# Second attention layer: exponent shift, row sums and clip moved between ScalarE and VectorE, steps reordered, batch loop written out

### What does this kernel compute?

```
s = clip(x @ Ws, -32, 32)                 # per head and token, 64 slots
z = cumlogsumexp(s, time); g = exp(z[t-1] - z[t]); p = exp(s - z)
hk[t] = hk[t-1] * g + k[t] p[t]^T ;  ok[t] = (q[t] / 8) @ hk[t]
pv = softmax(ok over the 64 slots)
hv[t] = hv[t-1] * g + p[t] v[t]^T ;  o[t] = pv[t] @ hv[t]
o = o * rsqrt(mean(o^2) + eps) * g_norm * silu(x @ Wg) ; return o @ Wo
```

### What was edited?

The clip of `s` is now done on the exponents, between exp(-32) and exp(32): ScalarE reads the PSUM bank and writes `et`, VectorE clips it in place, and the bank is free when ScalarE has read it. Queries are negated, so the softmax's maximum becomes a minimum; ScalarE then takes the exponent straight from PSUM with that minimum as bias, in eight instructions of 64 slots, each also giving its row sum; VectorE's subtraction and its sum of rows are gone. `sum_states` is split in two, with the value states later, and the steps of the three engines have another order. TensorE's loop over batches is written out.

```diff
 
             def act_project_steps(it, j):
 
-                def queries_and_keys():
+                def queries():
                     act.wait_ge(q_done, it + 1)
-                    nc.scalar.activation(q_[j], ps[:, 0, :], ACT.Copy, scale=DK ** -0.5 / W_SCALE).then_inc(q_ready, 1)
+                    nc.scalar.activation(q_[j], ps[:, 0, :], ACT.Copy, scale=-DK ** -0.5 / W_SCALE).then_inc(q_ready, 1)
+
+                def keys():
                     act.wait_ge(k_done, it + 1)
                     nc.scalar.activation(kt_[j], ps[:, 1, :], ACT.Copy, scale=1 / W_SCALE).then_inc(k_ready, 1)
 
                 def gates():
 
-                    act.wait_ge(s_clipped, it + 1)
-                    nc.scalar.activation(et[j], clipped, ACT.Exp, scale=1 / W_SCALE).then_inc(e_ready, 1)
+                    act.wait_ge(s_done, primed(it + 1))
+                    nc.scalar.activation(et[j], ps[:, 0, :], ACT.Exp, scale=1 / W_SCALE).then_inc(s_read, 1)
 
                 def values(c):
...
-                return [queries_and_keys, gates] + [values(c) for c in range(NCH)]
...
                 act.wait_ge(e_turned, it + 1)
                 nc.scalar.copy(etok.rearrange("p c n -> p (c n)"), ps[:, turned + 1, :]).then_inc(etok_ready, 1)
 
-            def act_squares1(it):
-                act.wait_ge(o_done, it + 1)
-                for c in range(NCH):
+            def act_squares1(it, chunks):
+                if chunks[0] == 0:
+                    act.wait_ge(o_done, it + 1)
+                for c in chunks:
                     for h in range(2):
                         last = nc.scalar.activation(og[:, c, h, :], ps[:, 6 + h, c * DV:(c + 1) * DV],
                                                     ACT.Square, accum_out=ssq1[:, 2 * c + h:2 * c + h + 1])
-                last.then_inc(ssq1_ready, 1)
+                if chunks[-1] == NCH - 1:
+                    last.then_inc(ssq1_ready, 1)
+
+            def act_softmax(j, chunks):
+
+                turned = 4 - 2 * j
+                for c in chunks:
+                    for g in (2 * c, 2 * c + 1):
+                        w = slice(g * 64, (g + 1) * 64)
+                        last = nc.scalar.activation(pv[:, w], ps[:, turned + 1, w], ACT.Exp, bias=top[:, g:g + 1],
+                                                    scale=-1.0, accum_out=total[:, g:g + 1])
+                    last.then_inc(pv_ready, 1)
 
             def act_pair(it, p, j, nxt, before, turn_x=None, last_pair=False):
 
                 if turn_x:
                     turn_x()
                 if before:
-                    act_squares1(it - 1)
+                    act_squares1(it - 1, range(NCH) if turn_x else (0, 1))
                 if nxt:
                     nxt[0]()
+                if before and not turn_x:
+                    act_squares1(it - 1, (2, 3))
+                if nxt:
+                    nxt[1]()
                 if not before:
                     act_keep_tokens(it, j)
                 if nxt:
-                    nxt[1]()
-                act.wait_ge(shifted_ready, it + 1)
-                nc.scalar.activation(pv, shifted, ACT.Exp).then_inc(pv_ready, 1)
-                if nxt:
                     nxt[2]()
                     nxt[3]()
+                act.wait_ge(top_ready, it + 1)
+                act_softmax(j, (0, 1))
+                if nxt:
+                    nxt[4]()
+                act_softmax(j, (2, 3))
                 if before:
                     act_keep_o(it - 1, p - 1)
                 if nxt:
-                    nxt[4]()
                     nxt[5]()
+                    nxt[6]()
                 if not last_pair:
                     act_keep_tokens(it + 1, 1 - j)
...
 
             def dve_project_steps(it, j):
                 def clip():
-                    dve.wait_ge(s_done, primed(it + 1))
-                    dve.wait_ge(e_ready, primed(it))
-                    nc.vector.tensor_scalar(clipped, ps[:, 0, :], CLAMP * W_SCALE, -CLAMP * W_SCALE, ALU.min, ALU.max).then_inc(s_clipped, 1)
+                    dve.wait_ge(s_read, it + 1)
+                    nc.vector.tensor_scalar(et[j], et[j], math.exp(CLAMP), math.exp(-CLAMP), ALU.min, ALU.max).then_inc(e_ready, 1)
 
...
+                        nc.vector.tensor_copy(state_v[:, 0, :], step).then_inc(statev_ready, 1)
                     else:
                         dve.wait_ge(statev_ready, it * 3 + c)
-                        nc.vector.tensor_tensor(state_v[:, c, :], ps[:, bank, c * 128:(c + 1) * 128], state_v[:, c - 1, :],
-                                                ALU.add).then_inc(statev_ready, 1)
+                        nc.vector.tensor_tensor(state_v[:, c, :], step, state_v[:, c - 1, :], ALU.add).then_inc(statev_ready, 1)
 
             def dve_pair(it, p, j, nxt, before, turn_x=None, between=None):
 
                 turned = 4 - 2 * j
                 if turn_x:
                     turn_x()
-                if before:
+                    sum_key_states(it, j)
                     variance1(it - 1)
-                sum_states(it, j)
-                if before:
-                    norm_and_gate(it - 1, 1 - j, (0,))
-                elif nxt:
-                    nxt[0]()
+                else:
+                    if before:
+                        variance1(it - 1)
+                    sum_key_states(it, j)
+                    if before:
+                        norm_and_gate(it - 1, 1 - j, (0, 1))
 
                 dve.wait_ge(ok_done, it + 1)
                 dve.wait_ge(cinv_ready, primed(it + 1))
                 nc.vector.tensor_tensor(okn, ps[:, turned, :], cinv, ALU.mult).then_inc(okn_ready, 1)
+                if turn_x:
+                    norm_and_gate(it - 1, 1 - j, (0, 1))
                 if before:
-                    norm_and_gate(it - 1, 1 - j, (1,))
-                    if nxt:
-                        nxt[0]()
+                    norm_and_gate(it - 1, 1 - j, (2, 3))
                 if between:
                     between()
 
                 dve.wait_ge(ok_turned, it + 1)
-                nc.vector.reduce_max(top, ps[:, turned + 1, :].rearrange("p (g m) -> p g m", m=64), axis=AX.X).then_inc(top_ready, 1)
-                dve.wait_ge(top_ready, it + 1)
-                nc.vector.tensor_tensor(shifted.rearrange("p (g m) -> p g m", m=64),
-                                        ps[:, turned + 1, :].rearrange("p (g m) -> p g m", m=64),
-                                        top.unsqueeze(2).to_broadcast([128, 8, 64]), ALU.subtract).then_inc(shifted_ready, 1)
-                if before:
-                    norm_and_gate(it - 1, 1 - j, (2, 3))
+                nc.vector.tensor_reduce(top, ps[:, turned + 1, :].rearrange("p (g m) -> p g m", m=64), axis=AX.X,
+                                        op=ALU.min).then_inc(top_ready, 1)
                 if nxt:
                     dve.wait_ge(og_ready, primed(it))
                     nxt[1]()
+                    nxt[0]()
+                    running_sum_first(it + 1, 1 - j)
+                    nxt[2]()
+                sum_value_states(it, j)
                 dve.wait_ge(pv_turned, it + 1)
                 nc.vector.tensor_tensor(pc, ps[:, turned, :], cinv, ALU.mult).then_inc(pc_ready, 1)
-                if nxt:
-                    nxt[2]()
-                dve.wait_ge(pv_ready, it + 1)
-                dve.wait_ge(total2_ready, primed(it))
-                nc.vector.reduce_sum(total, pv.rearrange("p (g m) -> p g m", m=64), axis=AX.X).then_inc(total_ready, 1)
-                if nxt:
-                    running_sum_first(it + 1, 1 - j)
                 if before:
                     keep_o_low(it - 1, p - 1)
+                if nxt:
+                    nxt[3]()
                 dve.wait_ge(b_done, it + 1)
                 bank = 2 + 2 * j
                 for h in range(2):
                     nc.vector.tensor_tensor(am[j][:, h], ps[:, bank + h, :].rearrange("p (a t) -> p a t", t=TOK), mask_head,
                                             ALU.mult).then_inc(b_masked, 1)
-                dve.wait_ge(total_ready, it + 1)
+                dve.wait_ge(pv_ready, (it + 1) * NCH)
+                dve.wait_ge(total2_ready, primed(it))
                 dve.wait_ge(var1_ready, primed(it))
                 nc.vector.scalar_tensor_tensor(total2, total, GNORM_EPS * W_SCALE ** 2, total, ALU.mult, ALU.mult).then_inc(total2_ready, 1)
                 if nxt:
                     mask_scores(it + 1, 1 - j)
-                    nxt[3]()
+                    nxt[4]()
                     running_sum_second(it + 1, 1 - j)
-                    nxt[4]()
                     inverse_sum(it + 1)
 
...
 
             nc.vector.memset(state_k, 0.0)
             first = dve_project_steps(0, 0)
+            first[1]()
             first[0]()
-            first[1]()
             first[2]()
...
                     ok_before(it, j)
                     nxt[1]()
                     nxt[2]()
-                elif before:
```

(72 more changed lines are left out.)

### Where does the old version spend its time?

The page is one execution under the profiler, slowest core; times in us unless marked ns, Lnnn a source line. Parts: engine busy times, 40 slices in busy tenths (PEclk is TensorE's granted clock), DMA queues, the critical chain, the costliest instruction groups (busy, mean ns, idle before and its releaser), DMA issues.

```text
span 1243.3 us, 23480 instructions
## 1 busy us (share of the span) xinstructions
PE 1100.4 (89%) x8763; PEld 696.7 (56%) x8776; DVE 903.2 (73%) x1762; ACT 556.4 (45%) x1369; POOL 88.3 (7%) x61
## 2 busy tenths in 40 slices
PE   5767988875689999999999999999999997979997
PEld 3522233332356666856666856666866666736664
DVE  3875567778679898479898479888488988275544
ACT  3766887864234444134444134444134443133332
POOL 1100000000130101000101000100000010000000
PEclk9879999897799999999999999999999998999999
DMA  2401001010200000000000000000000003000000
GB/s 67 192 34 64 1 31 59 19 60 0 85 1 1 0 0 18 2 2 1 0 0 17 2 2 1 0 0 1 2 1 2 0 0 123 1 17 1 34 34 35
DMA packets 7410, 28.26 MB, mean 23 GB/s; under 512 B 1585, under 2 KB 2097, under 8 KB 6449
## 3 DMA queue, kind: packets, MB, share of 16 engines
q1 hardware_dynamic: 7344, 27.35, 6.0%
HBM read 21.05 MB, written 2.10 MB: 19 GB/s over the span
## 4 chain that ended last, share of the span: by engine, by line
issue 78%; PE 9%; DVE 8%; ACT 2%; POOL 1%; DMA 1%; POOLq 0%; DVEq 0%; ACTq 0%; SPq 0%
PE ps L1206 2%; ACT region_b_sb L432 2%; PE ps L1196 2%; PE ps L1263 1%; DVE region_b_sb L746 1%; PE ps L1230 1%; PE ps L1246 1%; DVE region_a_sb L771 1%; DMA region_b_sb<-in_w_out 1%; DVE region_b_sb L764 1%; DVE x_sb L256 1%; DVE bn_sb L240 1%; PE ps L1214 1%; DVE region_b_sb L766 1%; POOL ln_rstd_sb L233 0%
## 5 line engine op out<-in xcount | busy, mean ns | idle before, releaser
L1381 PE MATMUL ps<-region_a_sb 128*128 (+1 forms) x768 | 183.9, 382 | 21.3 <-DVE region_b_sb L878 19.8
L1366 PE MATMUL ps<-region_a_sb 128*128 128x512 f16 x576 | 136.2, 382 | 8.7 <-issue 3.3
L432 ACT ACTIVATE region_b_sb<-ps 128x1024 f32<-128x1024 f32 x128 | 123.2, 1027 | 28.6 <-PE ps L1196 28.5
L1381 PEld LDWEIGHTS ps<-region_a_sb 128*128 128x128 f16 x768 | 71.6, 98 | 100.4 <-issue 19.7
L513 ACT ACTIVATE region_b_sb<-ps 128x256 f32<-128x256 f32 x128 | 48.6, 380 | 132.9 <-PE ps L1381 132.9
L905 DVE RECIPROCAL region_b_sb<-region_b_sb 128x512 f32<-128x512 f32 x32 | 107.1, 3346 | 0.0
L373 POOL TENSOR_TENSOR region_b_sb<-region_b_sb,half_sb 128x8 f32<-128x8 f32 x32 | 52.4, 1638 | 591.0 <-DVE region_b_sb L910 591.0
L1366 PEld LDWEIGHTS ps<-region_a_sb 128*128 (+1 forms) x576 | 53.8, 98 | 69.4 <-issue 11.8
L1623 PE MATMUL ps<-region_b_sb,region_a_sb 128*128 128x512 f16 x384 | 85.4, 384 | 4.9 <-DVE region_b_sb L1115 4.8
L1546 PE MATMUL ps<-w_out_sb,region_b_sb 128*128 128x256 f16 x768 | 85.1, 273 | 0.0
L537 ACT ACTIVATE region_a_sb<-ps 128x128 f32<-128x128 f32 x256 | 66.6, 292 | 33.7 <-PE ps L1536 33.7
(11 more groups left out here) (169 smaller groups left out, 2037.6 us busy)
## 6 DMA issues: line engine op xcount, KB each, us to landing
w_out_sb<-in_w_all SPq DMA_DIRECT2D x16, 448.0 KB, 4.0
xs_sb<-x_sb SPq DMA_DIRECT2D x8, 512.0 KB, 3.7
region_b_sb<-in_w_ff SPq DMA_DIRECT2D x3, 1024.0 KB, 4.9
region_b_sb<-in_x_t SPq DMA_DIRECT2D x4, 512.0 KB, 3.5
x_sb<-in_x SPq DMA_DIRECT2D x1, 2048.0 KB, 7.7
region_b_sb<-in_w_out SPq DMA_DIRECT2D x1, 2048.0 KB, 8.6
region_a_sb<-in_w_ug SPq DMA_DIRECT2D x1, 2048.0 KB, 8.0
out_x<-x_sb SPq DMA_DIRECT2D x4, 512.0 KB, 2.6
```

Of the source, the lines that this page charges most:

```text
L432: nc.scalar.activation(probs[:, s % 4], ps[:, 2 * (s % 2):2 * (s % 2) + 2, :], ACT.Exp).then_inc(exp_done, 1)
L1366: last = nc.tensor.matmul(ps[:, bank, :], columns_of(w, k, p, n * 128, 128), xp[:, k, :], start=(i == 0), stop=(i == len(products) - 1))
L1381: last = nc.tensor.matmul(ps[:, c % 2, :], xp[:, k, c * TOK:(c + 1) * TOK], columns_of(w, k, p, QKS, VG), start=(i == 0), stop=(i == len(p ...
```

### What were the times without the change?

| What | Value |
|---|---|
| median of three runs | 1246.56 us (1244.22 to 1246.86) |
| profiled execution, its own time | 1245.12 us |
| span of the profiled execution | 1243.3 us |
| PE busy | 1100.4 us (89%) |
| DVE busy | 903.2 us (73%) |
| ACT busy | 556.4 us (45%) |
| POOL busy | 88.3 us (7%) |
| mean granted TensorE clock | 0.964 |

### Did it help?

The kernel now needs 1.4% less time.

The changed kernel took 1229.04 us (median of four runs, 1225.76 to 1231.53) against 1246.71 us before (four runs too, with one more than above): 17.7 us less, a ratio of 0.986 with a 95% interval of 0.9837 to 0.9884. The profiled execution took 1231.38 us, its span 1229.5 us.

A forecast was written before the change was run, and what follows sets the result against it. The prediction took TensorE to bound the layer. Its terms, 17 (clip wait) + 3 (loop) + 3 (batch-end waits) - 3 (late exponents), gave 20 us less: 1226.5 us, range 1214 to 1241.

The forecast's parts named there:

- TensorE bounds the layer; at most its idle time can go: Whole layer: TensorE busy 96.46 of 100 us, no matmul removed, so at most some 4 us in 100 can go.
- The wait for the clip vanishes: First value projection's wait for the clip that frees its bank, 0.54 us a pair, vanishes: 17 us over the layer.
- The eight exponents come 0.1 us late: Softmax on ScalarE: eight instructions take about 2.0 us for one of 0.63; last quarter 0.1 us late per pair, 3 us back.
- The case for a slower kernel: Softmax instructions queued between two value copies arrive 1.4 us late every pair: about 1268 us; slower by over 0.2%, chance 0.08.
- Relieving VectorE is worth nothing by itself: Softmax: removing VectorE's subtraction and row sum relieves an engine that does not set the end, and gains nothing by itself.
- The loop's return costs 3.3 us: TensorE's loop over batches: its return to the start cost 3.3 us in two places; written out, this goes.
- Waits at the batches' ends give 3 us: Batches' ends: waits for softmax exponent and key states, 2.6 and 2.5 us in 560, give back about half, 3 us.

### Why was the prediction right?

The main cause of the 17.7 us is that TensorE no longer stands idle before the first value projection of each pair, where it had waited for VectorE's clip to free a PSUM bank. From the start of the matmul group before it, the transposes of the normalised `ok`, to what follows took 1.17 us in every middle pair and takes 0.44 now. Part of this 0.73 us, 0.27 us a pair, went back to a new wait for the softmax, so that a middle pair took 19.51 us instead of 19.94. The loop over batches, written out, gave another 3.5 us, read from the steps over the batches' ends.

- *TensorE bounds the layer; at most its idle time can go.* Right. It was busy for 98.47 of 100 us afterwards, 96.46 before, with the same matmuls.
- *The wait for the clip vanishes, 0.54 us a pair, 17 us.* The mechanism was right, the size too small: 0.73 us. The 0.54 us came from a list of waits, which counts from the modelled end of the matmul before; from start to start more is seen. The prediction took two things together, the new order of the steps and the move of the clip (ScalarE reads the bank, VectorE clips afterwards), and both are needed. With the clip's move alone a middle pair took 19.70 us, because TensorE still waited for ScalarE's pass over the bank. With the new order and the loop alone, clip and softmax left on VectorE, it also took 19.70, because the clip's 0.69 us now delayed the normalised `ok`. With move, order and loop together, the softmax left on VectorE, it took 19.24: 0.70 us gained, more than the two parts' 0.24 each.
- *The eight exponents come 0.1 us late, 3 us back.* This is the term that was mis-sized most: 0.27 us a pair. They were priced at 0.25 us each by the squares; they started about 0.3 us apart, and two copies between the halves, started 0.26 us apart, came on top. With shift and row sums back on VectorE, and the row sum behind the two masks that TensorE waits for soon, the kernel took 1222.94 us, 0.983 of the kernel before against 0.986 for the change, and a middle pair 19.24 us instead of 19.51. The case for a slower kernel, the exponents 1.4 us late in every pair, did not come: TensorE's other work hid all but the 0.27.
- *Relieving VectorE is worth nothing by itself.* Right in the middle pairs, by the same run: VectorE did the work again, and TensorE's list of waits shows none there. The step to a batch's last pair took 0.63 us more, and the place of the work mattered: with the row sum ahead of the masks a middle pair took 19.46 us.
- *The loop's return costs 3.3 us.* Right. With the loop put back, the two batch ends at which it returns took 1.8 and 1.65 us longer, and the third did not.
- *Waits at the batches' ends give 3 us.* Right by TensorE's waits from 400 to 960 us: of the two named, the 2.5 us for the key states are gone, and the 2.6 us for the softmax are 2.1 now, by its smaller exponents. A wait ahead of the next batch's first projection grew from 1.5 to 2.8 us against that. In steps, the last pairs and the batches' ends gave 9.0 us, where the sum had 9.4: 3.3 for the loop, 3 for these waits and 3.1 for clip and softmax in the seven pairs that lie there.

What the sum left out is the layer's own start and end, 1.7 and 1.05 us lost. At the start the second pair's s projection waits for the queries' copy, which stands on ScalarE behind a 3.60 us cast of the output weights. The waits of TensorE from 320 to 365 us, before:

```profile
PE ps L1366 <- ACT region_b_sb L500: 2.7, 1, 2.7
```

and after:

```profile
PE ps L1379 <- ACT region_b_sb L499: 6.6, 1, 6.6
```

Counted from the layer's first projection, TensorE got there 3.3 us sooner and waited for the same cast, which ended 0.7 us later. The other 1.0 us goes with a lower clock in the products behind that projection: after the 6.6 us wait the granted clock was 0.50 (1.2 of 2.4 GHz) from 348 to 351 us and 0.57 from 351 to 354; before, it was 0.53 from 344.5 to 347.5 us and 1.00 from 347.5 to 352.

In the sum the errors nearly cancel, which is luck: per middle pair 0.54 - 0.10 = 0.44 us was forecast and 0.73 - 0.27 = 0.46 seen in the two steps, of which 0.43 reached the pair. The forecast of 20 us was 2.3 too high, about what the layer's start and end lost. In the traces of the eight kernels measured, the start took 35.3 to 37.3 us and the end 4.4 to 7.1, without regard to the order of the steps, so this last part is not shown to belong to the change.

### What carries over to other kernels?

A wait on a shared buffer has two handles, what is put between producer and consumer and which engine frees the buffer; here either alone gave 0.24 us a pair and both gave 0.70. With the old order TensorE still waited for the one pass over the bank, whichever engine made it; with the pass left on VectorE in the new order, it delayed the next thing in that engine's queue. Work that is off the bounding engine's path should be priced by where it stands in its queue, not by its sum: the same row sum cost 0.22 us a middle pair ahead of the masks and nothing behind them, though the step to a batch's last pair then took 22.22 us instead of 21.76. When one long instruction is cut into several small ones on an idle engine, look at when the last of them ends.

### What did the runs show of the hardware?

- VectorE's clip of 512 fp32 columns took 0.69 us from PSUM and 0.42 us in place. The Trainium skill, "VectorE: DVE Perf Modes", section "The perf-mode tier table (the rule you actually need)", gives `tensor_scalar` a double rate for fp32 in SBUF. The Trainium skill, "VectorE: DVE Perf Modes", section "Why PSUM operands drop a tier", gives an fp32 operand in PSUM the single rate. The trace agrees in direction: 0.42 us is 0.61 of 0.69, not half.
- With the loop put back, each return of the outer loop made the step over the batch's end 1.8 or 1.65 us longer. TensorE idled for 1.68 and 1.48 us there, and the profile shows nothing that it waited for. The return of the inner loop of two pairs left no mark: all six steps between a batch's middle pairs took 19.50 us, whether or not it falls into them. The Trainium skill, "Runtime: NRT & Kernel Launch", section "Instruction fetch mechanics", says that a taken branch to code outside the window that is held has to fetch it first; the outer loop agrees, and the runs do not show what was held.
- In the last pair of the layer, with no next pair to project, TensorE waited 2.09 and 0.79 us, and its clock fell to 0.50, which is 1.2 of 2.4 GHz. In the kernel before it waited there too, 1.83, 1.21 and 2.17 us, and the clock was 0.51 from 1049 to 1054 us. The windows view of the changed kernel there:

```profile
1033.00:1039.00 6.00, 4.97 (x29) 3.66 (x29) 2.85 (x6) 3.38 (x17) 0.00 (x0) 0.50 0.00 1
```

and its `o` product, at full clock in a middle pair and then in the last:

```profile
1003.64 1.95 PE L1544 MATMUL ps<-region_b_sb 128*128 128x128 f32 x16
...
1040.54 3.25 PE L1544 MATMUL ps<-region_b_sb 128*128 128x128 f32 x16
```

The same 16 matmuls took 3.25 us instead of 1.95. In the kernel before the last pair's took 2.05, with the clock back at 1.00 from 1055 to 1058 us. From its start to the next matmul this product took 3.09 us against 1.89, which is the 1.05 us that the layer's end lost and 0.15 more. It does not follow the change: with the clip's move alone, in the old order, it took 3.27 us, and with the loop put back, in the new order, 2.05.
